# Shifted-window attention: the image arrives by pairs of windows in two layouts, and the maxima go ahead of a bias product

**Trace summary.** How to read it: one execution, slowest core, us unless ns; L and a number is a source line. 1 busy time by engine, 2 the same in 40 slices (tenths; PEclk the granted TensorE clock), 3 DMA queues, 4 the chain that set the end, 5 groups by cost and what they waited for, 6 DMA issues and landing times. The chain is left out here.

```text
span 3509.6 us, 97954 instructions
## 1 busy us (share of the span) xinstructions
PE 3067.7 (87%) x35943; PEld 2272.2 (65%) x35943; DVE 2367.2 (67%) x6126; ACT 1579.9 (45%) x3176; POOL 1278.1 (36%) x1616
## 2 busy tenths in 40 slices
PE   2999999998879979999888888888885699999998
PEld 1676767666657756777788666566663466666776
DVE  2556555666645557887687677777785577777888
ACT  1445444545434433333300333333331467777887
POOL 0345444544443321111000156556566000007776
PEclk6556555666659989999899988878796799999999
DMA  2000000000002210000000011111111334433333
GB/s 93 18 20 20 20 21 20 21 20 21 20 26 61 72 60 19 24 18 24 1 4 3 23 44 49 45 47 41 42 48 49 90 96 95 98 94 96 99 99 91
DMA packets 298401, 162.27 MB, mean 46 GB/s; under 512 B 98301, under 2 KB 289161, under 8 KB 297737
## 3 DMA queue, kind: packets, MB, share of 16 engines
q1 hardware_dynamic: 281608, 123.16, 13.0%
q0 software_dynamic: 16384, 33.59, 3.2%
HBM read 66.74 MB, written 71.30 MB: 39 GB/s over the span
## 5 line engine op out<-in xcount | busy, mean ns | idle before, releaser
L2308 DVE TENSOR_TENSOR e_glo<-e_g,e_ghi 128x512 f16<-128x512 f32 x540 | 375.2, 695 | 168.5 <-ACT e_ghi L2215 160.4
L2210 ACT ACTIVATE e_g<-psum,b 128x512 f32<-128x512 f32 x540 | 371.1, 687 | 183.5 <-PE psum L2364 166.2
L2194 POOL DMA_INDIRECT e_got<-ys_dram,e_idx x256 | 252.5, 986 | 514.8 <-DMA ys_dram<-e_yo 423.3
L2381 PE MATMUL psum<-w2hi,e_ghi 128*128 (+1 forms) x2160 | 395.6, 220 | 9.4 <-DVE e_glo L2308 7.8
L2385 PE MATMUL psum<-w2hi,e_glo 128*128 (+1 forms) x2160 | 391.2, 220 | 0.0
L2383 PE MATMUL psum<-w2lo,e_ghi 128*128 (+1 forms) x2160 | 391.1, 220 | 0.0
L1743 POOL DMA_INDIRECT xs_dram<-m_xt,m_idxl x256 | 266.3, 1040 | 112.8 <-issue 71.9
L2381 PEld LDWEIGHTS psum<-w2hi,e_ghi 128*128 128x128 f16 x2160 | 210.8, 98 | 116.9 <-issue 45.4
L702 PEld LDWEIGHTS psum<-vd,pT 128*64 128x64 f32 x4096 | 204.1, 203 | 60.7 <-issue 34.7
L483 POOL TENSOR_TENSOR pT<-pT,rpbx 128x512 f32<-128x512 f32 x128 | 164.0, 1281 | 207.8 <-ACT pT L531 207.7
L702 PE MATMUL psum<-vd,pT 128*64 128x18 f32 x4096 | 218.1, 259 | 22.0 <-POOL pT L483 22.0
(11 more groups left out here) (332 smaller groups left out, 7947.1 us busy)
## 6 DMA issues: line engine op xcount, KB each, us to landing
ys_dram<-e_yo SPq DMA_DIRECT2D x71, 256.0 KB
f_xm<-x_dram SPq DMA_DIRECT2D x32, 256.0 KB
mid_dram<-f_xm SPq DMA_DIRECT2D x32, 256.0 KB
l_t<-mid_dram SPq DMA_DIRECT2D x16, 512.0 KB
m_t<-mid_dram SPq DMA_DIRECT2D x16, 512.0 KB
res_dram<-m_rest SPq DMA_DIRECT2D x16, 512.0 KB
e_acc<-res_dram SPq DMA_DIRECT2D x32, 256.0 KB, 2.8
out_dram<-e_acc SPq DMA_DIRECT2D x32, 256.0 KB, 2.2
```

The source lines that it names most:

```text
L2194: gp.indirect_dma_start(out=got[:, q % 2, k, t, :], out_offset=None, in_=ys, in_offset=bass.IndirectOffsetOnAxis(idx[:, q // 2, i:i + 1], 0))\
L2210: ac.activation(g32[:, c % 4, :], bank(c % 4), ACT.Gelu, bias=bias, scale=1.0 / WSCALE)\
L2308: ve.tensor_tensor(glo[:, c % 4, :], g32[:, c % 4, :], ghi[:, c % 4, :], ALU.subtract)\
L2381: pe.matmul(o, ghi[:, c % 4, g], w2hi[:, e, f, :], start=first and t == 0, stop=False, skip_group_check=True)
```

**Old kernel.**

| what | value |
|---|---|
| time, median of 3 executions | 3532.99 us (3512.68 to 3536.15) |
| the profiled execution's own time | 3511.41 us |
| its span | 3509.6 us |
[...]
| TensorE busy, whole span | 3067.7 us (87%) |
| VectorE, ScalarE, GpSimd busy | 67%, 45%, 36% |
| first matmul of the attention phase | 74.78 us |
| attention phase 100 to 400 us: TensorE busy, clock | 285.34 us, 0.55 |
| attention phase 400 to 700 us | 285.24 us, 0.57 |
| attention phase 700 to 1000 us | 266.49 us, 0.64 |

**Task.**

```python
shifted = jnp.roll(x, (-SS, -SS), axis=(1, 2))                       # SS = 4
win = shifted.reshape(B, H_//WS, WS, W_//WS, WS, C).transpose(0, 1, 3, 2, 4, 5).reshape(-1, N, C)
qkv = (win @ qkv_w.T + qkv_bias).reshape(-1, N, 3, NH, hd).transpose(2, 0, 3, 1, 4)
attn = jnp.einsum('bhnd,bhmd->bhnm', _l2n(q), _l2n(k)) * scale + rpb[None]   # and the mask
attn = jax.nn.softmax(attn, axis=-1)
out = jnp.einsum('bhnm,bhmd->bhnd', attn, v)                         # windows back to the image
x = x + _ln(out @ proj_w.T + proj_b, norm1_g, norm1_b)
# then an MLP, landmark attention and experts, all untouched
```

**Patch.** The host now rolls the images and lays them out by pairs of windows, once with tokens on the partitions (`x`) and once with channels on the partitions (`xT`). An image comes in two transfers, into buffers for two images. TensorE no longer turns the input and ScalarE no longer copies it out of PSUM. The matmuls for v move from odd beats to even beats and to the front of their PSUM bank. The outputs `x1` have room for two images instead of one; the stores stay as they were. The input projections run one beat less ahead. On VectorE the maxima (before: line 609) go ahead of the bias product (before: line 604).

```diff
--- before.py
+++ after.py
@@ -340,8 +340,8 @@
 
             wqkT, projT, g1, be1, qb2, pb2, msk, eps, mx2, selk, rpbx, vd = (
                 W[k] for k in "wqkT projT g1 be1 qb2 pb2 msk eps mx2 selk rpbx vd".split())
-            xw = sb("xw", [P, NP, C])
-            xT = sb("xT", [P, 2, 4, N])
+            xw = sb("xw", [P, 2, NP, C])
+            xT = sb("xT", [P, 2, 2 * NP, N])
             qk = sb("qk", [P, 2, 2, 2, C])
             sq = sb("sq", [P, 4 * C])
             nrm = sb("nrm", [P, 4 * NH])
@@ -358,21 +358,21 @@
             st = sb("st", [P, 4, 6])
             mv = sb("mv", [P, 4, 2])
             rstd = sb("rstd", [P, 4])
-            x1 = sb("x1", [P, NP, C])
+            x1 = sb("x1", [P, 2, NP, C])
 
             beside = psum[:, 0:4 * 512].rearrange("q (j c) -> q j c", j=4)
             heads, turned = beside[:, :, 0:256], beside[:, :, 256:512]
             bias = rpbx[:].rearrange("p (j g) n -> p j (g n)", j=4)
             heads_out = bank(7)[:, 0:NH * (HD + 1)].rearrange("q (h d) -> q h d", d=HD + 1)
             psig = lambda name, per=1, by=1: signal("w_" + name, per, by)
-            x_in = [psig(f"x_in{p}", 1, 16) for p in range(NP)]
-            stored = [psig(f"stored{p}", 1, 16) for p in range(NP)]
+            x_in = [psig(f"x_in{r}", 2, 16) for r in range(2)]
+            stored = [psig(f"stored{p}", 1, 16) for p in range(2 * NP)]
             (s_ps, mx_ok, mT_ps, mT_ok, t_ps, pe_ok, o_ps, pd_ok, rs_ok, on_ok, onT_ps, onT_ok, v_ps, v_ok, pj_ps, st_ok, mv_ok, h_ok, ve_ok, rstd_ok,
              xb_ok, x1_ok, hr_ok) = (psig(k) for k in (
                  "s_ps mx_ok mT_ps mT_ok t_ps pe_ok o_ps pd_ok rs_ok on_ok onT_ps onT_ok v_ps v_ok pj_ps st_ok mv_ok h_ok ve_ok rstd_ok "
                  "xb_ok x1_ok hr_ok").split())
-            xT_ps, xT_ok, qk_ps, qk_ok, sq_ok, ss_ok, ln_ok, seed_ok, qn_ok, tr_ps, kT_ok = (
-                psig(k) for k in "xT_ps xT_ok qk_ps qk_ok sq_ok ss_ok ln_ok seed_ok qn_ok tr_ps kT_ok".split())
+            qk_ps, qk_ok, sq_ok, ss_ok, ln_ok, seed_ok, qn_ok, tr_ps, kT_ok = (
+                psig(k) for k in "qk_ps qk_ok sq_ok ss_ok ln_ok seed_ok qn_ok tr_ps kT_ok".split())
             pr_ok = psig("pr_ok", 2)
             qm_ok, newton = psig("qm_ok", 4), psig("newton", 4)
 
@@ -385,7 +385,7 @@
                     else:
                         b, p = (b + p // NP if p // NP else b), p % NP
                     self.b, self.p = b, p
-                    self.u, self.odd = p // 2, p % 2
+                    self.u, self.odd, self.r = p // 2, p % 2, b % 2
 
                 def real(self):
                     return not isinstance(self.b, int) or 0 <= self.b < NB
@@ -413,12 +413,12 @@
 
             def landed(eng, q):
                 if q.real():
-                    eng.wait_ge(x_in[q.p].sem, 16 * PIECES[q.p] * (q.b + 1))
+                    eng.wait_ge(x_in[q.r].sem, x_in[q.r].at(q.b // 2 + 1, 0))
 
             def written(eng, q):
 
                 if q.real():
-                    eng.wait_ge(stored[q.p].sem, 16 * PIECES[q.p] * (q.b + 1))
+                    eng.wait_ge(stored[NP * q.r + q.p].sem, 16 * PIECES[q.p] * (q.b // 2 + 1))
 
             def pieces(q, dram):
 
@@ -437,36 +437,38 @@
 
             def beats(eng, body):
 
-                for s in range(-6, NP * NB + 4):
+                for s in range(-5, NP * NB + 4):
                     body(Pair(0, s))
 
             with nc.Block() as block:
                 @block.sync
                 def _(sp):
-                    def load(q):
-                        if q.real():
-                            met(sp, xb_ok, q - 8)
-                            apart(sp)
-                            unit(sp, xT_ps, q - 8)
-                            apart(sp)
-                            for q0, n, src in pieces(q, A["x"]):
-                                sp.dma_start(xw[q0:q0 + n, q.p, :], src).then_inc(x_in[q.p].sem, 16)
-
-                    for p in range(4):
-                        load(Pair(0, p))
+                    def load(b):
+
+                        met(sp, xb_ok, Pair(b - 2, 7))
+                        unit(sp, v_ps, Pair(b - 2, 6))
+                        unit(sp, qk_ps, Pair(b - 2, 6))
+                        apart(sp)
+                        sp.dma_start(xT[:, b % 2], A["xT"][b]).then_inc(x_in[b % 2].sem, 16)
+                        sp.dma_start(xw[:, b % 2], A["x"][b]).then_inc(x_in[b % 2].sem, 16)
+
+                    load(0)
+                    load(1)
 
                     def beat(s):
-                        load(s + 10)
+                        n = s + 12
+                        if n.p == 0 and n.real() and n.b >= 2:
+                            load(n.b)
                         q = s - 2
                         if q.real():
                             met(sp, x1_ok, q)
                             apart(sp)
                             for q0, n, dst in pieces(q, x1d):
-                                sp.dma_start(dst, x1[q0:q0 + n, q.p, :]).then_inc(stored[q.p].sem, 16)
+                                sp.dma_start(dst, x1[q0:q0 + n, q.r, q.p, :]).then_inc(stored[NP * q.r + q.p].sem, 16)
 
                     beats(sp, beat)
-                    for p in range(NP):
-                        written(sp, Pair(NB - 1, p))
+                    for p in range(2 * NP):
+                        written(sp, Pair(NB - 2, p))
 
                 @block.gpsimd
                 def _(gp):
@@ -474,8 +476,8 @@
                         q = s + 4
                         if q.real():
                             landed(gp, q)
-                            written(gp, q - 8)
-                            gp.tensor_tensor(x1[:, q.p, :], xw[:, q.p, :], be1[:], ALU.add).then_inc(xb_ok.sem, 1)
+                            written(gp, q - 16)
+                            gp.tensor_tensor(x1[:, q.r, q.p, :], xw[:, q.r, q.p, :], be1[:], ALU.add).then_inc(xb_ok.sem, 1)
                         if s.real():
                             met(gp, pr_ok, s)
                             p = pT[:, s.odd, 0:2]
@@ -496,7 +498,7 @@
                             apart(gp)
                             gp.tensor_tensor(h1[:, q.odd, :], h1[:, q.odd, :], rstd[:, k:k + 1].to_broadcast([P, C]), ALU.mult)                                .then_inc(hr_ok.sem, 1)
                             met(gp, hr_ok, q)
-                            gp.tensor_tensor(x1[:, q.p, :], x1[:, q.p, :], h1[:, q.odd, :], ALU.add).then_inc(x1_ok.sem, 1)
+                            gp.tensor_tensor(x1[:, q.r, q.p, :], x1[:, q.r, q.p, :], h1[:, q.odd, :], ALU.add).then_inc(x1_ok.sem, 1)
 
                     beats(gp, beat)
 
@@ -545,12 +547,6 @@
                         masked(q, 2)
                         masked(q, 3)
                         exponential(s)
-                        q = s + 6
-                        if q.real():
-                            unit(ac, xT_ps, q)
-                            unit(ac, v_ps, q - 4)
-                            ac.activation(xT[:, q.u % 2].rearrange("p w t -> p (w t)"), bank(5)[:, 0:2 * P], ACT.Copy)\
-                                .then_inc(xT_ok.sem, 1)
 
                     def odd(s):
                         turned_out(s - 2)
@@ -574,12 +570,14 @@
                             unit(ac, ss_ok, q - 2)
                             ac.activation(sq[:], qk[:, q.u % 2].rearrange("p a k c -> p (a k c)"), ACT.Square)\
                                 .then_inc(sq_ok.sem, 1)
+                        q = s + 3
+                        if q.real():
                             unit(ac, v_ps, q)
                             met(ac, o_ps, q - 7)
                             for k in range(2):
                                 half = slice(64 * k, 64 * k + 64)
                                 i = ac.activation(vd[half, q.u, :, :, k, 0:HD],
-                                                  bank(5)[half, 256:512].rearrange("p (w h d) -> p w h d", w=4, d=HD), ACT.Copy)
+                                                  bank(5)[half, 0:256].rearrange("p (w h d) -> p w h d", w=4, d=HD), ACT.Copy)
                             i.then_inc(v_ok.sem, 1)
 
                     ac.preload_act_table_set("natural_log_exp_and_others")
@@ -596,18 +594,18 @@
                             met(ve, onT_ps, q - 2)
                             ve.tensor_tensor(on[:, q.odd, :].rearrange("p (h d) -> p h d", d=HD), heads_out[:, :, 0:HD],
                                              rs[:].unsqueeze(2).to_broadcast([P, NH, HD]), ALU.mult).then_inc(on_ok.sem, 1)
+                        q = s + 1
+                        if q.real():
+                            met(ve, s_ps, q)
+                            met(ve, mT_ps, q - 2)
+                            ve.tensor_reduce(mx2[:, q.kind(), :].rearrange("p (j r) -> p j r", j=4)[:, :, 0:4],
+                                             heads.rearrange("q j (g m) -> q j g m", g=4), X, ALU.max).then_inc(mx_ok.sem, 1)
                         q = s - 1
```

(31 more changed lines are left out.)

**Predicted.** The prediction took TensorE to bound the attention phase, busy for 19.64 of 20 us at clock 0.50. Transposes 35, stall 25 and clock 20 summed to 80 us, so 3453 us, range 3350 to 3505.

**After the run.** Run time went down by 8.4%.

The kernel after took 3295.31 us (median of 10 executions, 3218.47 to 3358.86) against 3526.44 us before (median of 10, 3507.44 to 3536.15). The ratio is 0.916, with a 95% interval of 0.9125 to 0.9196. The profiled execution took 3268.44 us, with a span of 3266.4 us against 3509.6 us.

What follows compares the result with a forecast made beforehand.

Steps and rivals of the forecast that it cites:

- The matmuls for v only change their beat: Attention phase, TensorE: moving v's matmuls was claimed to change only their beat; no gain was counted for it.
- The clock, counted as 20 us: Attention phase: without stalls TensorE's fast-clock stretches should last longer, an estimate of 20 us with much room above.
- The sync engine: Attention phase: its 80 small transfers an image were read as delaying stores GpSimd waits for; half of these go.
- The stall of 25 us: Attention phase: TensorE's wait for GpSimd's bias product behind a late store, 22.0 us in 12 waits, about 25 overall.
- The transposes, 35 us: Attention phase, TensorE: removing two transposes a unit, 0.57 us each unit, on the path, saves some 35 us.
- VectorE's order: Attention phase: VectorE's reordering was claimed to be worth little where TensorE is full; no size given.
- The risk named: Attention phase: moving v thins the dense odd beat, clock stays 0.50, beats stay long: 3575 us; slower by over 1%: 0.03.

**Why the prediction was wrong.**

The forecast was 3453 us with a range of 3350 to 3505; 3295 us came out. The direction was right; the size, 80 us, was about a third of the 231 us that came out.

**The main cause.** The change that the forecast took for free, moving v's matmuls from the odd to the even beat, kept TensorE's clock at 1.00 for 88% of the attention phase's beats (99 of 112) instead of 20% (21 of 105), once the sync engine no longer stalled it. Both conditions are needed. With the whole change but v left in the odd beat, the kernel took 3554 us and no beat was wholly at the full clock. With the whole change but 40 small input transfers an image, it took 3482 us and 24 of 107 beats were fast. With the input transfers and buffers alone changed and v in the odd beat, it took 3428 us. With the whole change but the two transposes of a unit kept as unused work it took 3264 us, 164 less than with the input transfers alone. That the move matters by what it puts into the even beat, and not by what it takes from the odd one, is shown by two kernels: with v computed in both beats it took 3267 us, and with most of v left out of both 3492 us. In the two kernels where the even beat held none or one of v's eight matmuls and no input transposes, the clock stayed down, whether the odd beat held v or not; with the two transposes there and a free sync engine about half the beats were fast, 51 of 96; with v there and the sync engine free, 82 to 93% in four kernels.

**"The matmuls for v only change their beat."** This half sentence is the step that failed. It counted TensorE's work and found the same amount. The amount was indeed the same, but the clock followed what the even beat held: with v moved there 3295 us, with v left in the odd beat 3554. The row that should have warned was in view: TensorE busy for 19.64 of 20 us and still granted only 0.50. Busy time alone did not settle the clock in these runs. It stayed down at 97.36% busy with v left out, and it stayed up in the kernel after at 90.17% busy (400 to 500 us), with a wait of 0.4 us in nearly every beat (38.9 us in 88 waits, 200 to 700 us).

**The clock, counted as 20 us.** It was worth about 215 us, stalls included. The mechanism named, fast stretches that end in a stall behind a late store, is there (a wait of 3.77 us for GpSimd ends one, and the next block of sums takes 1.90 us instead of 1.11), but it is the smaller part: with the transfers and buffers alone changed and the stalls gone, the kernel came down by 95 us to 3428 us and no further, where stalls and clock together had been put at 45. The bound could have been taken from the trace of the kernel before: a unit takes 10.47 us at the fast clock and 15.39 at the slow one, so 64 units have 315 us in them, and some 250 with a fifth of the beats fast already. Nor do stalls account for all of it: with the input transfers alone changed the clock stayed at 0.50 from 400 to 700 us with TensorE 98% busy and no wait longer than 0.4 us, and work that nothing uses took the kernel with v in the odd beat from 3554 to 3267 us.

**The sync engine.** The forecast named 80 small transfers an image but did not multiply: 80 x 0.71 = 57 us, and the image took 57.7 us over the whole phase. TensorE at the half clock throughout would need 61.6 us of beats an image and at the full clock 41.9, so the sync engine already set the pace: by that estimate 57.7 us leaves room for a fifth of the beats at the full clock, and 21 of 105 were. With v in the even beat and the small input transfers kept, the kernel lands on the same bound: 891 us of attention for 16 images, 56 us each, with 24 of 107 beats fast. For the issuing engine, 42 issues an image instead of 80 turned 9.2 us of waiting in 800 us into 147.6 us in 500; the two transfers that took the place of 40 took it 0.34 and 0.43 us to issue.

**The stall of 25 us.** The mechanism was right, TensorE waiting for GpSimd's bias product behind a late store: that wait, 22.0 us in 12 waits before, is gone, and GpSimd's wait for stores with it.

**The transposes, 35 us.** Too large, and what they are worth depends on what stands beside them. With v in the odd beat, taking them out left a unit at the half clock at 15.46 us against 15.39, because TensorE then waited 0.44 us in every unit for ScalarE's copy of the turned output (22.8 us in 52 waits). The clock lost by it too: with the transposes there and v in the odd beat 51 of 96 beats were fast and the kernel took 3428 us, without them none and 3554 us (xT from memory and VectorE's order differ as well). With v in the even beat, keeping them as unused work made a unit 0.32 us longer at the full clock and 0.37 at the half clock (the two take TensorE 0.41 and 0.64 us), 20 to 24 us in all, but the kernel took 3264 us, no slower than without: the spread of the clock is larger. In neither place was their absence worth their length.

**The risk named.** It had the mechanism upside down: it feared that taking v out of the dense odd beat would lose the fast clock, and priced that at 3575 us (its own terms, 64 x 0.7 us more, give 3578). Leaving v there is what loses it, at 3554 us.

**VectorE's order.** It was put at little, and nothing speaks against that: 3297 us with the old order and 3295 with the new, in a spread that would hide some tens of us.

What stays open is why the clock still falls in the kernel after, near 348 and 567 us, with no wait ahead of it longer than 0.8 us, and what it is in the even beat's work that holds the clock up. All that was tried there were v's matmuls (128 rows by 64 columns), eight or one of them, and the two transposes; no run varied their width or number in steps.

**What to carry to other kernels.**

When TensorE is nearly always busy and its clock still reads 0.50 (19.64 of 20 us busy here), look at how its work is spread over the repeating pattern, not only at its sum: move some of it into the short beats, and try unused matmuls there to see what the clock is worth. Before counting on a faster engine, multiply out the next one, here the issues per image times the time of one issue. And take a removed instruction as a gain only after looking at which wait it had covered.

**What the runs showed of the hardware.**

- TensorE, 94 to 95% busy in every 100 us from 200 to 1000 us with v in the odd beat and 97% in every 100 us from 100 to 900 us with v left out, had not one beat whose two blocks of sums took 1.11 us (of 106 and of 118). With eight more matmuls a unit in the even beat, used by nothing, it was 113 of 121 beats, and the time fell by 287 us (3554 to 3267 us).
- The same block of sums took 1.90 us at a granted clock of 0.50 and 1.11 us at 1.00: 1.71 times, not twice. For the eight matmuls of v it was 1.12 and 0.69 us, for the two transposes of the kernel before 0.64 and 0.41 us. What makes up the rest was not measured.
- A transfer of 8 or 16 KB took the sync engine about 0.7 us to issue (four stores of 16 KB in a row 2.83 us, eight of 8 KB 5.32 us in the kernel before). Transfers of 512 KB took it 0.34 and 0.43 us in the kernel after.
- A clock of 1.00 in these profiles can stand where no clock was recorded: with most of v left out there is no record before 1028.7 us, the column reads 1.00 from 100 us on, and every block of sums recorded whole took 1.90 us.
